# Three query projections and seven row-maximum jobs moved into the front, a scaling moved to VectorE, and a wait moved ahead in the value product

### What does this kernel compute?

```python
h = _layernorm(x) * (1 + cb) + sb
nx = _rmsnorm(X, g1)                      # X is h
Q = (nx @ Wq.T).reshape(B, S, H, dk).transpose(0, 2, 1, 3)
Kc = nx @ Wkc.T
Vc = nx @ Wvc.T
scores = jnp.einsum('bhsd,btd->bhst', Q, Kc) * scale
attn = jax.nn.softmax(scores, axis=-1)
out = jnp.einsum('bhst,btd->bhsd', attn, Vc)
...
X = X + out
nx = _rmsnorm(X, g2)
# router, top 2 of 8 experts, shared expert
```

### What was edited?

FRONT gets the other three chunks of the first queries (`q_mm`, `q_hi`, `q_lo` 0 0 1 to 3) and the first seven `max_mm` jobs of the second query block. The loop loses them, and the second block's other maxima are spread from the loop's beginning. `nx_scale` (32 times, 16 of them in FRONT) goes from ScalarE to VectorE. In `av` the wait for PL stands ahead of the three matmuls and no longer between the second and the third. `front_done` waits for the longer front.

```diff
@@ FRONT
-rsqrt2 5; k_mm 0 3; q_hi 0 0 0; q_lo 0 0 0; v_mm 0 3; squares 6; max_mm 0 0 0 0; shift2 7;
-max_mm 0 0 0 1; max_mm 0 0 0 2; rsqrt2 6; max_mm 0 0 0 3; max_mm 0 0 1 0;
-max_mm 0 0 1 1; squares 7; max_mm 0 0 1 2; max_mm 0 0 1 3; max_mm 0 0 2 0;
-max_mm 0 0 2 1; rsqrt2 7; max_mm 0 0 2 2; max_mm 0 0 2 3; max_mm 0 0 3 0;
-max_mm 0 0 3 1; max_mm 0 0 3 2; max_mm 0 0 3 3; max_row 0 0; max_turn 0 0;
+rsqrt2 5; k_mm 0 3; q_hi 0 0 0; q_lo 0 0 0; v_mm 0 3; squares 6; max_mm 0 0 0 0; shift2 7; q_mm 0 0 1;
+max_mm 0 0 0 1; max_mm 0 0 0 2; q_hi 0 0 1; q_lo 0 0 1; rsqrt2 6; max_mm 0 0 0 3; max_mm 0 0 1 0;
+max_mm 0 0 1 1; squares 7; max_mm 0 0 1 2; q_mm 0 0 2; max_mm 0 0 1 3; max_mm 0 0 2 0; q_hi 0 0 2;
+q_lo 0 0 2; max_mm 0 0 2 1; rsqrt2 7; max_mm 0 0 2 2; max_mm 0 0 2 3; q_mm 0 0 3; max_mm 0 0 3 0;
+max_mm 0 0 3 1; q_hi 0 0 3; q_lo 0 0 3; max_mm 0 0 3 2; max_mm 0 0 3 3; max_row 0 0; max_mm 0 1 0 0;
+max_mm 0 1 0 1; max_turn 0 0; max_mm 0 1 0 2; max_mm 0 1 0 3; max_mm 0 1 1 0; max_mm 0 1 1 1; max_mm 0 1 1 2;
@@ loop_order
-        maxima += spread(max_jobs(n // 4, n % 4), 24 * (n - 1) - 8 if n > 1 else 3, 24 * (n - 1) + 15)
+        maxima += spread(max_jobs(n // 4, n % 4), 24 * (n - 1) - 8, 24 * (n - 1) + 15)
+    maxima = [x for x in maxima if x[1] not in FRONT]
...
-        if bh == 0:
-            todo += spread(q_jobs(0, 0)[3:6], 0, 2.5) + spread(q_jobs(0, 0)[6:], 5, 17)
@@ front_done
-        w.wait_ge(sem("ql"), 2)
-        w.wait_ge(sem("qd"), 2)
+        w.wait_ge(sem("ql"), 8)
+        w.wait_ge(sem("qd"), 8)
@@ nx_scale, from scalar to vector
-            act.activation(nx[:, n % NNX, :], X2[:, n, :], ACT.Copy, scale=rs2[:, n:n + 1]).then_inc(sem("nx"), 1)
+            dve.tensor_scalar(nx[:, n % NNX, :], X2[:, n, :], rs2[:, n:n + 1], None, ALU.mult).then_inc(sem("nx"), 1)
@@ av, tensor
             w.wait_ge(sem("pt_h"), gs + 1)
+            low_done(w, gs)
             out_of(w, ("v_mm", b, kp // 2, 0))
             if first and gs:
                 w.wait_ge(sem("o"), gs // 8)
             pe.matmul(PS[0:65, 4, :], VH[:, t, :], PH[:, h, c], start=first, stop=False)
             pe.matmul(PS[0:65, 4, :], VL[:, t, :], PH[:, h, c], start=False, stop=False)
-            low_done(w, gs)
             pe.matmul(PS[0:65, 4, :], VH[:, t, :], PL[:, h, c], start=False, stop=last).then_inc(sem("av"), 1)
```

More of the change, by code:

```diff
@@ L910, in _ @@
                 "turn_logits": turn_logits, "spread_pi": spread_pi, "turn_pi": turn_pi, "norm2": norm2,
-                "squares": squares, "nx_scale": nx_scale, "nx_turn": nx_turn, "k_mm": k_mm, "v_mm": v_mm, "q_mm": q_mm, "q_hi": q_hi,
+                "squares": squares, "nx_turn": nx_turn, "k_mm": k_mm, "v_mm": v_mm, "q_mm": q_mm, "q_hi": q_hi,
                 "norm": norm, "norm_root": norm_root, "rl_turn": rl_turn, "choose": choose, "split_up": split_up,
@@ L1135, in rsqrt2, with nx_scale @@
             dve.reciprocal(rs2[:, ts], rs2[:, ts]).then_inc(sem("h2"), 1)
+        def nx_scale(b, i):
+            n = b * NT + i
+            w.wait_ge(sem("h2"), n // 4 + 1)
+            nx_free(w, n)
+            dve.tensor_scalar(nx[:, n % NNX, :], X2[:, n, :], rs2[:, n:n + 1], None, ALU.mult).then_inc(sem("nx"), 1)
         def k_mm(b, c):
@@ L1421, in _ @@
                 "softmax": softmax, "dots": dots, "fold": fold, "oproj": oproj, "norm2": norm2, "shift2": shift2,
-                "rsqrt2": rsqrt2, "k_mm": k_mm, "v_mm": v_mm, "q_lo": q_lo, "max_mm": max_mm,
+                "rsqrt2": rsqrt2, "nx_scale": nx_scale, "k_mm": k_mm, "v_mm": v_mm, "q_lo": q_lo, "max_mm": max_mm,
                 "max_row": max_row, "max_turn": max_turn, "z_inv": z_inv, "proj": proj, "norm_root": norm_root,
```

### Where does the old version spend its time?

One profiled execution on the slowest core, in us unless ns is written; L12 is line 12 of the kernel. 1 busy time (PEld: TensorE's weight loads), 2 busy tenths in 40 slices (PEclk: granted clock), 3 DMA queues, 4 the chain that ended last, 5 costly groups with the idle time before them and its releaser, 6 DMA issues.

```text
span 1426.5 us, 18520 instructions
## 1 busy us (share of the span) xinstructions
PE 1266.6 (89%) x5896; PEld 901.3 (63%) x5896; DVE 1071.2 (75%) x2044; ACT 905.3 (63%) x1482; POOL 353.8 (25%) x381
## 2 busy tenths in 40 slices
PE   4777668999999999999999999999867799999994
PEld 2334534666666666666665667766535687888783
DVE  4956766988888787888878888889833757547688
ACT  2355765777877767766787766777636756555451
POOL 0443431112211212111212201111272001723346
PEclk9999888999999999999999999999988899999998
DMA  5000018000000000000000001001020423556644
GB/s 200 8 1 30 30 61 293 4 8 5 5 8 5 8 5 5 4 8 4 9 5 5 8 5 57 8 4 30 19 88 24 148 66 102 200 156 179 183 124 148
DMA packets 61375, 80.69 MB, mean 57 GB/s; under 512 B 12002, under 2 KB 51682, under 8 KB 61026
## 3 DMA queue, kind: packets, MB, share of 16 engines
q1 hardware_dynamic: 36384, 46.81, 10.1%
q0 software_dynamic: 10752, 21.18, 5.3%
q10 hardware_dynamic: 14146, 11.52, 2.4%
HBM read 41.79 MB, written 37.62 MB: 56 GB/s over the span
## 4 chain that ended last, share of the span: by engine, by line
PE 61%; DVE 15%; ACT 8%; POOL 5%; issue 4%; DMA 4%; ACTq 1%; POOLq 0%; SPq 0%; DVEq 0%
PE PS L1819 8%; PE PS L1748 7%; PE PS L1751 7%; PE PS L1765 6%; PE PS L1768 6%; PE PS L1766 6%; PE PS L1716 6%; DVE mx L1161 4%; PE PS L1845 4%; DVE PL L1190 3%; POOL xbuf L1540 2%; PE PS L1702 2%; POOL y L1552 2%; PE PS L1803 1%; PE PS L1729 1%
## 5 line engine op out<-in xcount | busy, mean ns | idle before, releaser
L783 ACT ACTIVATE PT<-PS 128x1024 f32<-128x1024 f32 x256 | 262.5, 1026 | 193.8 <-PE PS L1751 193.4
L1161 DVE TENSOR_REDUCE mx<-PS 128x1 f32<-128x512 f32 x512 | 336.6, 684 | 63.0 <-PE PS L1716 62.1
L1190 DVE TENSOR_TENSOR PL<-PT,PH 128x1024 fp32r<-128x1024 f32 x256 | 314.8, 1230 | 17.0 <-ACT PH L786 16.5
L786 ACT ACTIVATE PH<-PT 128x1024 fp32r<-128x1024 f32 x256 | 271.6, 1061 | 8.1
L1765 PE MATMUL PS<-PH,VH 128*65 128x512 f32 x512 | 214.9, 420 | 2.1 <-ACT OZ L795 2.1
L1768 PE MATMUL PS<-PL,VH 128*65 128x512 f32 x512 | 205.0, 400 | 11.7 <-DVE PL L1190 11.6
L1766 PE MATMUL PS<-PH,VL 128*65 128x512 f32 x512 | 203.9, 398 | 0.0
L1716 PE MATMUL PS<-KA,Q 128*128 128x512 f32 x384 | 153.0, 407 | 10.9 <-DVE mx L1161 7.0
L1748 PE MATMUL PS<-Q,KA 128*128 128x512 f32 x384 | 129.2, 418 | 3.1 <-DMA Q<-mT 3.1
L1751 PE MATMUL PS<-Q,KB 65*128 65x512 f32 x384 | 121.8, 398 | 0.0
L1768 PEld LDWEIGHTS PS<-PL,VH 128*65 128x65 f32 x512 | 70.3, 137 | 64.5 <-DVE PL L1190 15.3
(11 more groups left out here) (243 smaller groups left out, 2503.2 us busy)
## 6 DMA issues: line engine op xcount, KB each, us to landing
xbuf<-xT SPq DMA_DIRECT2D x26, 384.0 KB, 4.5
xg<-xbuf SPq DMA_DIRECT2D x78, 128.0 KB, 2.2
ybuf<-yo ACTq DMA_DIRECT2D x78, 128.0 KB
nxT<-in_wexp SPq DMA_DIRECT2D x9, 768.0 KB, 4.4
x<-in_x SPq DMA_DIRECT2D x8, 512.0 KB, 11.9
x_scratch<-x SPq DMA_DIRECT2D x2, 2048.0 KB, 6.8
Z<-z_scratch POOLq DMA_DIRECT2D x32, 128.0 KB, 3.3
nxT<-x_scratch SPq DMA_DIRECT2D x32, 128.0 KB, 3.5
```

The source lines that it names most:

```text
L783: act.activation(PT[:, gs % 4, :], PS[:, bk:bk + 2, :].rearrange("p a n -> p (a n)"), ACT.Exp, scale=0.125).then_inc(sem("pt"), 1)
L786: act.activation(PH[:, gs % 4, :], PT[:, gs % 4, :], ACT.Copy).then_inc(sem("pt_h"), 1)
L1161: dve.tensor_reduce(mx[:, qb % 2, i, c:c + 1], PS[:, k, :], AX, ALU.max).then_inc(sem("dve_out"), 1)
L1190: dve.tensor_tensor(PL[:, gs % 4, :], PT[:, gs % 4, :], phf[:, gs % 4, :], ALU.subtract).then_inc(sem("pl"), 1)
```

### What were the times without the change?

| | |
|---|---|
| three runs | 1424.93, 1428.52, 1430.25 us, median 1428.52 |
| profiled execution | 1428.52 us, span 1426.5 us, mean granted clock 0.963 |
| busy | PE 1266.6 us (89%), DVE 1071.2 (75%), ACT 905.3 (63%), POOL 353.8 (25%) |
| DVE row maximum, L1161 | 512 times, mean 684 ns |
| PE waits for PL, L1768 | 11.7 us of idle time in all |
| 160 to 200 us | DVE busy 27.39 us, ACT 33.02, POOL 17.32, PE 32.80 |
| 199.40 to 213.90 us | PE busy 5.69 us, DVE 11.30, granted clock 0.68 |
| 242.40 to 251.10 us | PE busy 8.68 of 8.70 us, granted clock 1.00 |

### What was predicted before the run?

Behind the front TensorE bounds the loop, so step 8's start counts. Step 8 2 us later and 1 us for the restart, written as +2.5, plus 0.5 for PL: near 3 us slower, 1431 us, between 1422 and 1440.

### Did it help?

The kernel now needs 0.55% more time.

| | before | after |
|---|---|---|
| median of 20 runs each | 1429.41 us | 1437.34 us |
| range | 1424.93 to 1435.55 | 1434.08 to 1442.79 |
| profiled execution / span | 1428.52 / 1426.5 us | 1436.41 / 1434.5 us |
| mean granted clock | 0.963 | 0.957 |
| DVE busy / ACT busy | 1071.2 / 905.3 us | 1089.7 / 892.1 us |

The changed kernel is slower: ratio 1.0055, 95% interval 1.0042 to 1.0068. All of it arises by the first steps of the second query block of the first head: step 9, the second step of that block, starts 8.55 us later, and the span is 8.0 us longer.

The account below looks back on a forecast made before the run.

Parts of the forecast that it names:

- some 10 us without another limit: Start of the loop's step 8: without another limit it would come some 10 us sooner.
- The step on the queue: SyncE after the front: second copy of maxima sits behind the zero fills, drained at about 252; step 8 2 us later.
- The growth of the front's last part: VectorE in the front: seven maxima and six splits add about 9 us, with 1 us of friction.
- the scaling of nx moved to VectorE: Front before 199 us: moving the scaling off ScalarE, which leads the chain there, gains 2 us, not 8.
- The net growth of the front: End of the front: 8 us later net, with 1 us of friction counted.
- the restart of PE at the lower clock: PE at step 8: after about 10 us idle it restarts at the lower clock, 1 us more.
- The earlier wait for PL: Value product, mainly last steps: holds back two more matmuls where VectorE is late, 0 to 2 us, say 0.5.
- The strongest way to the other side: Front on ScalarE shrinks by 8 us, fills start no later, 1421 us; faster by over 0.5% was given 0.18.

### Why was the prediction right on the direction and the queue, and wrong on the scaling and the size?

It said slower by about 3 us, 1431 us in a range of 1422 to 1440; the kernel took 1437.34 against 1429.41 us, 8 us slower. It gave 0.28 to a loss of over 0.5% and 0.54 to a change within 0.5%; the ratio of 1.0055 lies just in the former. The direction came by the mechanism that it named. That the time still fell into the range owes something to the range's width, as the loss was over twice the one forecast.

**The main cause.** The change lengthens the front by 12.3 us (its end moves from 212.40 to 224.70 us). SyncE issues 26 zero fills of 384 KB directly behind the front, for 28.64 us, and only then the 2 KB copy of the second query block's maxima. TensorE (PE) needs that copy for step 8, the first attention step of that block. The copy thus goes out at 253.79 us, though its data were turned at 240.09, and PE stands still for 11.09 us. With the fills issued four at a time behind such copies the same changed kernel took 1424.38 us in place of 1437.34, 0.35% faster than the kernel before (ratio 0.9965, interval 0.9942 to 0.9988). The same move in the kernel before changed nothing that could be told from noise (0.999, interval 0.9972 to 1.0007), as there the copy came 5 us after the fills had been issued. The change's gain was thus real: with the fills moved step 8 started at 244.60 us, before at 250.98, 6.4 us sooner, where the prediction had some 10 us without another limit. In the changed kernel it sat behind a queue and turned into a wait.

**The step on the queue: right.** The prediction had the copy behind the fills, PE idle for about 10 us, and a restart at the lower clock. It was 11.09 us, and then 5.50 us at a granted clock of 0.52. The fills took 28.64 us to issue, as before the change, so they ended as much later as the front did: step 8 started at 257.04 us where the prediction had 253, and the front's end was 4.3 us later than it had.

**The growth of the front's last part: right in size.** The prediction counted nine microseconds on VectorE for seven row maxima and six roundings of queries that move into the front, with one more for friction. From the first maximum to the front's end it took 13.1 us before (199.34 to 212.40) and 22.4 us after (202.34 to 224.70), 9.3 more.

**The step that failed: the scaling of nx moved to VectorE.** The prediction counted 2 us of gain in the front from moving this job, since ScalarE led the chain of work there. The traces show a loss: the first maximum came 3.0 us later, not 2 us sooner. From a dot product on VectorE ahead of everything that the change touches to the first maximum, the kernels with the scaling on VectorE took 57.9 us each, those with it on ScalarE 55.0 to 56.2. With the scaling alone put back on ScalarE this stretch of the changed kernel fell by 2.5 us, and by 2.5 us again where the fills had been moved. Put back, it made the changed kernel about 2.7 us faster by the ratios (1.0036 against 1.0055, intervals that overlap; 1.6 us by the medians), and 4 us by the medians once the fills were out of the way. Two things were overlooked. VectorE was itself busy for 27.39 of the 40 us from 160 to 200 us and had 16 operations added, and ScalarE waited more there for VectorE's `nm`, the shift of the layernorm (9.2 us, before 6.2). And three of the 16 scalings lasted 1.52 to 2.43 us in place of 0.35, each ending as GpSimd's operation of the same moment ended. In the kernel before, `nm` on VectorE already showed it, with 164 ns at the least and 2319 at the most, and the prediction mentioned GpSimd without pricing it. The Trainium skill, "SBUF — State Buffer", section "Who interferes with whom", says that VectorE and GpSimd share a pair of ports under an exclusive lock and names tensor_scalar among the operations that can need it; the trace agrees with it here, 2.06 us ending 0.14 us behind GpSimd's end. That the lock is what stretches these operations was not tried by a run; which share of the 2.5 us is stretching and which plain load stays open. The three long scalings exceed the median by 5.0 us in all, more than the delay: part of that lay off the path or only took the place of a long `nm`, as at about 150 us, where `nm` took 2.31 us before the change and 0.16 after.

**Two terms were too small.** The net growth of the front was put at 8 us and was 12.3, the difference being the failed step (the first maximum 3.0 us later, some 2.5 of them by the scaling, where 2 were counted as gained) less 0.7 us in the last part (9.3 for 9 and 1 of friction). And the restart of PE at the lower clock was put at 1 us; steps 8 and 9 lay 5.5 us apart in place of 3.0, so it cost 2.5. Together: step 8 was 6.1 us later where 2 were forecast, plus 2.5 makes 8.55 us at step 9, and the span grew by 8.0. The sum had a slip as well: its terms of 2 us for step 8, 1 for the restart and 0.5 for the wait for PL make 3.5 us, and it wrote 2.5 and 0.5, near 3.

**The earlier wait for PL**, the remainder of the rounded exponentials, in the value product was put at 0.5 us. With it put back between the second and third matmul the kernel took 1439.93 us, ratio 1.0076 with an interval of 1.0046 to 1.0105 around the changed kernel's 1.0055: no cost of it can be seen.

**The strongest way to the other side**, that ScalarE's relief shortens the front by 8 us so that the fills start no later, did not happen: the front before the first maximum grew by 3.0 us.

### What carries over to other kernels?

When work is moved across a point at which an engine starts a long burst of DMA, follow what stands behind the burst in the issuing engine's program: the burst moves with the point, and a small urgent copy may now fall behind it. Here each of the later fills held SyncE for about 1.1 us. Put bulk transfers that are needed late behind the small ones that are needed soon, in portions; here that turned a loss of 0.55% into a gain of 0.35%. Before moving an operation to a less busy engine, look in the trace for operations there that sometimes last many times their least duration, and for what another engine does at those moments.

### What did the runs show that was not expected?

- After 11.1 us without work PE ran at a granted clock of 0.52 for 5.5 us, and at 1.00 from 262.5 us on. The Trainium skill, "TensorE: Matmul & The Clock Gate", section "Part 1: The HAM clock gate (the "warmup" mystery)", has the gate pass half of the pulses after idleness; the trace agrees.
- Whether the 10 MB of fills went out in one burst of 28.80 us or four at a time over the loop made no difference to the kernel before that the noise lets through (ratio 0.999, interval 0.9972 to 1.0007).
- Issuing a fill of 384 KB took SyncE 0.62 us at first and about 1.1 us later in the burst. At 1.1 us each that is an estimated 357 GB/s, near the 326 GB/s that the DMA engines moved at a busy share of 0.98 meanwhile. The issue thus went on at about the pace of the transfers, which is why a burst of 10 MB kept the copy back for over 28 us.
- Identical code ahead of the change's first part did not take identical time: the same dot product on VectorE started between 144.34 and 147.57 us in the seven traces. Differences of up to 3 us between two profiled executions are therefore read between landmarks here, not from the span's start.
